# Queries and keys of a decoder layer computed turned, for two batches at a time, with rotary cosines taken from PSUM and a new order of work

**Profiler page.** One profiled execution on the slowest core, in us unless ns is written; L12 is line 12 of the kernel. 1 busy time (PEld: TensorE's weight loads), 2 busy tenths in 40 slices (PEclk: granted clock), 3 DMA queues, 4 the chain that ended last, 5 costly groups with the idle time before them and its releaser, 6 DMA issues. The chain is left out here.

```text
span 966.9 us, 23079 instructions
## 1 busy us (share of the span) xinstructions
PE 870.2 (90%) x6694; PEld 675.8 (70%) x6694; DVE 724.2 (75%) x2124; ACT 701.3 (73%) x2471; POOL 557.8 (58%) x846
## 2 busy tenths in 40 slices
PE   4999999999999999999999897699999759998990
PEld 3777777777777777777777665577777537676760
DVE  3578888888888888888888878878888636754674
ACT  3788888888888888888888876578887525454564
POOL 5665555555555555555555655378886414577761
PEclk9999999999999999999999999899999779998995
DMA  4990000000000000000000000000000141114434
GB/s 130 261 106 10 10 8 8 8 8 8 11 8 8 8 11 11 8 8 8 8 9 10 10 9 11 9 26 27 30 23 18 35 122 34 37 55 140 138 99 131
DMA packets 63299, 39.17 MB, mean 41 GB/s; under 512 B 15904, under 2 KB 60192, under 8 KB 63232
## 3 DMA queue, kind: packets, MB, share of 16 engines
q1 hardware_dynamic: 58688, 28.89, 13.2%
q0 software_dynamic: 4544, 9.45, 2.9%
HBM read 21.51 MB, written 16.81 MB: 40 GB/s over the span
## 5 line engine op out<-in xcount | busy, mean ns | idle before, releaser
L465 ACT ACTIVATE prob<-ps,negmax 128x128 f32<-128x128 f32 x512 | 181.2, 411 | 10.2 <-DVE negmax L584 10.2
L385 POOL TENSOR_TENSOR prob<-prob,recip 128x512 f32<-128x512 f32 x128 | 136.9, 1078 | 43.0 <-DVE recip L589 42.9
L473 ACT ACTIVATE xprob<-ps,xmax 128x128 f32<-128x128 f32 x512 | 144.9, 420 | 21.4 <-DVE xmax L584 21.4
L394 POOL TENSOR_TENSOR qk_sin<-qk,sin_sb 128x128 f32<-128x128 f32 x256 | 115.3, 471 | 57.2 <-ACT qk L452 56.9
L465 ACT ACTIVATION_READ_ACCUMULATOR prob<-ps,negmax 128x1 f32 x512 | 129.4, 253 | 0.0
L584 DVE TENSOR_REDUCE xmax<-ps 128x4 f32<-128x512 f32 x128 | 87.3, 688 | 33.0 <-PE ps L873 32.6
L1518 POOL DMA_INDIRECT answered<-ysb,goes_to x78 | 77.3, 991 | 57.8 <-DVE ysb L1609 42.8
L452 ACT ACTIVATE qk<-ps 128x512 f32<-128x512 f32 x128 | 74.0, 605 | 48.7 <-PE ps L790 48.7
L400 POOL TENSOR_TENSOR qk<-qk_cos,qk_sin 128x256 f32<-128x256 f32 x128 | 94.4, 739 | 20.2 <-DVE qk_cos L593 20.2
L409 POOL TENSOR_TENSOR ve<-mv,eps 128x1 f32<-128x1 f32 x64 | 12.1, 189 | 158.2 <-DVE mv L607 157.7
L788 PE MATMUL ps<-w_lo,xT_hi 128*128 128x512 f32 x192 | 91.7, 478 | 7.4 <-DVE xT_lo L618 7.4
(11 more groups left out here) (211 smaller groups left out, 2243.8 us busy)
## 6 DMA issues: line engine op xcount, KB each, us to landing
xg<-placed SPq DMA_DIRECT2D x8, 528.0 KB, 7.2
yq<-answered SPq DMA_DIRECT2D x8, 512.0 KB, 4.6
placed<-blank_x SPq DMA_DIRECT2D x1, 3008.0 KB, 25.1
xf<-in_x SPq DMA_DIRECT2D x32, 64.0 KB, 1.9
xres<-in_x SPq DMA_DIRECT2D x32, 64.0 KB, 1.8
cx<-in_ctx SPq DMA_DIRECT2D x32, 64.0 KB, 1.8
out_y<-yo SPq DMA_DIRECT2D x8, 256.0 KB, 2.7
placed<-blank_x SPq DMA_DIRECT2D x1, 1984.0 KB, 23.3
```

The source lines that it names most:

```text
L385: nc.gpsimd.tensor_tensor(prob[:, n], prob[:, n], recip[:, n, :, None].broadcast_to([128, 4, S]), ALU.mult).then_inc(normed, 1)
L394: last = nc.gpsimd.tensor_tensor(sines[:, :, side, :], part[:, :, 1 - side, :], table, ALU.mult)
L465: last = nc.scalar.activation(prob[:, n, j, :], bank(name)[:, j * S:(j + 1) * S], ACT.Exp, bias=negmax[:, n, j:j + 1], accum_out=sums[:, n ...
L473: last = nc.scalar.activation(xprob[:, n, g, :], bank(name)[:, g * S:(g + 1) * S], ACT.Exp, bias=xmax[:, n, g:g + 1])
```

**Old kernel.**

- time, median of 3 (from, to): 971.66 us (971.34, 971.72)
- the profiled execution's own time: 968.75 us
- its span: 966.9 us
- TensorE busy (matmuls): 870.2 us, 90% of the span
- TensorE weight loads: 675.8 us, 70%
- VectorE: 724.2 us, 75%
- ScalarE: 701.3 us, 73%
- GpSimd: 557.8 us, 58%

**Reference program.**

```python
def attn(x, W_qkv, W_o):                      # 16 heads, DK = 64, rope_dim = 32
    qkv = jnp.einsum('bsm,qhdm->bqhsd', x, W_qkv)
    qk = qkv[:, :2, :, :, :rope_dim]
    qk_rot = qk * cos + _rotate_half(qk) * sin
    qkv = qkv.at[:, :2, :, :, :rope_dim].set(qk_rot)
    Q, K, V = (qkv[:, 0], qkv[:, 1], qkv[:, 2])
    scores = jnp.where(causal, -jnp.inf, jnp.einsum('bhqd,bhkd->bhqk', Q, K)) / sqrt(DK)
    out = jnp.einsum('bhqk,bhkd->bhqd', jax.nn.softmax(scores, axis=-1), V)
    return jnp.einsum('bsh,dh->bsd', out.transpose(0, 2, 1, 3).reshape(B, S, H * DK), W_o)
x = _layernorm(x + attn(x, W_qkv, W_o))
x = _layernorm(x + xattn(x, ctx, ...))
x = _layernorm(x + (x + experts(x)))
```

**Change tried.** Queries and keys are computed turned: the weights are the stationary operand and the turned x of two batches (256 columns) streams, queries in even slots and keys in odd ones, so features are on the partitions at once. The columns of the weights are put in another order, so that one group of 128 partitions holds 16 features of each of eight heads. The 16 transposes and the four copies after them go. The rotation works on whole 128x512 tiles: ScalarE copies PSUM to `raw`, VectorE multiplies PSUM by the cosines, GpSimd multiplies the copy, halves exchanged, by the sines and adds. The scores of a head are now two products over 32 partitions each in place of one over 64. The products that add the causal mask are issued at the slot's start, apart from the scores. There is a fifth stage (v, the values), so the pipeline has 36 slots in place of 35. All engines' orders and the table of PSUM banks are new. The first load of expert blocks holds 3 blocks in place of 7.

```diff
-AHEAD = 7
+AHEAD = 3
-STAGE = {"f": 0, "k": 1, "a": 2, "c": 3}
+STAGE = {"f": 0, "v": 1, "k": 2, "a": 3, "c": 4}
...
-                def qkv(n):
...
-                    cols = slice(n * COLS, (n + 1) * COLS)
-                    nc.tensor.matmul(dst, xT_hi[:], w_lo[:, cols], start=True, stop=False)
-                    nc.tensor.matmul(dst, xT_lo[:], w_hi[:, cols], start=False, stop=False)
-                    done(f"f.Q{n}", nc.tensor.matmul(dst, xT_hi[:], w_hi[:, cols], start=False, stop=True))
-                def qk_transpose(n):
-                    pe.wait_ge(roped, 4 * f + n + 1)
-                    dst = free(f"f.T{n}")
-                    for j in range(4):
-                        last = transpose(dst[:, j * S:(j + 1) * S],
-                                         qk[:, 8 * n + 2 * j:8 * n + 2 * j + 2, :].rearrange("p h k -> p (h k)"))
-                    done(f"f.T{n}", last)
+                def qk(n):
...
+                    hi, lo = xT_hi[r // 2], xT_lo[r // 2]
+                    for ab in range(2):
+                        at = (8 * p + 2 * n + ab) * S
+                        part = dst[:, 2 * ab * S:2 * (ab + 1) * S]
+                        nc.tensor.matmul(part, w_lo[:, at:at + S], hi[:], start=True, stop=False)
+                        nc.tensor.matmul(part, w_hi[:, at:at + S], lo[:], start=False, stop=False)
+                        last = nc.tensor.matmul(part, w_hi[:, at:at + S], hi[:], start=False, stop=True)
+                    done(f"f.Q{n}", last)
+                def causal_fill(n):
+                    nc.tensor.matmul(free(f"k.S{n}"), identb[:], causal[:].rearrange("p j s -> p (j s)"), start=True, stop=False,
+                                     skip_group_check=True)
...
-                    for j in range(4):
-                        for r in range(2):
-                            rows = slice(64 * r, 64 * r + 64)
-                            last = nc.tensor.matmul(dst[r][:, j * S:(j + 1) * S], qT[q][rows, 4 * u + j, :],
-                                                    kT[q][rows, 4 * u + j, :], start=False, stop=(j == 3),
-                                                    skip_group_check=True)
+                    pe.wait_ge(roped, 4 * (s - p))
+                    pair = (r - 2) % 4 // 2
+                    for g in range(4):
+                        for ab in range(2):
+                            for n in range(4):
+                                rows = slice(32 * n, 32 * n + 32)
+                                last = nc.tensor.matmul(bank(f"k.S{n}")[:, g * S:(g + 1) * S], qR[pair][rows, g, ab, p, :],
+                                                        kR[rows, g, ab, p, :], start=False, stop=(g == 3 and ab == 1), skip_group_check=True)
...
             def rope_sin(s, n):
-                drained(pool, s, f"f.Q{n}")
-                part = qk[:, 8 * n:8 * n + 8, 0:ROPE].rearrange("p h (a i) -> p h a i", a=2)
-                sines = qk_sin[:, 8 * n:8 * n + 8, :].rearrange("p h (a i) -> p h a i", a=2)
-                for side in range(2):
-                    table = sin_sb[:, None, side * ROPE // 2:(side + 1) * ROPE // 2].broadcast_to([128, 8, ROPE // 2])
-                    last = nc.gpsimd.tensor_tensor(sines[:, :, side, :], part[:, :, 1 - side, :], table, ALU.mult)
-                last.then_inc(sin_done, 1)
+                pool.wait_ge(raw_ready, 4 * s + n + 1)
+                wait(pool, roped, 4 * s + n - 1)
+                nc.gpsimd.tensor_tensor(crossed[n % 2][:], raw[n % 2][:, ::-1], sinT[:, :, None, :].broadcast_to([128, 2, 2, S]),
+                                        ALU.mult).then_inc(sin_done, 1)
...
+                nc.gpsimd.tensor_tensor(dst, dst, crossed[n % 2][:], ALU.add).then_inc(roped, 1)
...
-            def rope_cos(s, n):
-                drained(dve, s, f"f.Q{n}")
-                nc.vector.tensor_tensor(qk_cos[:, 8 * n:8 * n + 8, :], qk[:, 8 * n:8 * n + 8, 0:ROPE],
-                                        cos_sb[:, None, :].broadcast_to([128, 8, ROPE]), ALU.mult).then_inc(cos_done, 1)
+            def rope_cos(s, r, n):
+                dst = (kR if r % 2 else qR[r // 2])[:, n]
+                dve.wait_ge(raw_ready, 4 * s + n + 1)
...
+                nc.vector.tensor_tensor(dst.rearrange("p a b s -> p (a b) s"), bank(f"f.Q{n}").rearrange("p (a s) -> p a s", a=4),
+                                        cosT[:, None, :].broadcast_to([128, 4, S]), ALU.mult).then_inc(ring.drained[ring.bank(f"f.Q{n}")], 1)
...
-                    copy(s, "f.T0", qT[p][:, 0:4, :].rearrange("p c s -> p (c s)"))
...
-                    copy(s, "f.T3", kT[p][:, 4:8, :].rearrange("p c s -> p (c s)"))
...
-                    copy(s, "f.T1", qT[p][:, 4:8, :].rearrange("p c s -> p (c s)"))
...
-                    copy(s, "f.T2", kT[p][:, 0:4, :].rearrange("p c s -> p (c s)"))
...
-ROUTE_SLOT = 23
+ROUTE_SLOT = 24
```

More of the change, by code:

```diff
@@ L41, in __init__, with count @@
         self.drained = [sem(f"bank_drained{k}") for k in range(max(banks.values()) + 1)]
-        self.first_full = 3
+        self.first_full = 4
+        self.parity = 0
     def bank(self, name):
         return self.banks[name]
-    def count(self, s, name):
+    def count(self, s, name, back=0):
         mates = [other for other in self.order if self.banks[other] == self.banks[name]]
         if not isinstance(s, int):
-            return s * len(mates) + (self.count(self.first_full, name) - len(mates) * self.first_full)
+            each = len(mates) - sum(other in EVEN for other in mates) // 2
+            base = self.first_full + self.parity
+            return s * each + (self.count(base, name, back) - each * base)
         total = 0
-        for slot in range(s + 1):
-            for other in mates if slot < s else mates[:mates.index(name) + 1]:
-                if 0 <= slot - STAGE[other[0]] < B:
+        for slot in range(s - back + 1):
+            for other in mates if slot < s - back else mates[:mates.index(name) + 1]:
+                if 0 <= slot - STAGE[other[0]] < B and (slot % 2 == 0 or other not in EVEN):
                     total += 1
         return total
-STAGE = {"f": 0, "k": 1, "a": 2, "c": 3}
+EVEN = ("f.XT0", "f.XT1")
+STAGE = {"f": 0, "v": 1, "k": 2, "a": 3, "c": 4}
 def wait(eng, sem, value):
@@ L147, in attention_phase @@
         kb_all = sb("kb_all", [128, B])
-        blank_x = sb("blank_x", [128, D])
-        blank_ends = [sb(f"blank_ends{g}", [128, plan.blocks[g], ROW - D]) for g in range(plan.groups)]
-        blank_i = [sb(f"blank_i{g}", [128, plan.blocks[g]], I32) for g in range(plan.groups)]
         xf = [sb(f"xf{p}", [128, D]) for p in range(2)]
[L154 to L160, removed]
+        xT_hi = [sb(f"xT_hi{i}", [128, 2 * S], F32R) for i in range(2)]
+        xT_lo = [sb(f"xT_lo{i}", [128, 2 * S], F32R) for i in range(2)]
+        raw = [sb(f"raw{i}", [128, 2, 2, S]) for i in range(2)]
+        crossed = [sb(f"crossed{i}", [128, 2, 2, S]) for i in range(2)]
+        qR = [sb(f"qR{i}", [128, 4, 2, 2, S]) for i in range(2)]
+        kR = sb("kR", [128, 4, 2, 2, S])
+        cosT = sb("cosT", [128, S])
+        sinT = sb("sinT", [128, 2, S])
         v = [sb(f"v{p}", [128, H * DK]) for p in range(2)]
@@ L193, in attention_phase @@
         xprobT = sb("xprobT", [128, GRP, XG, S])
+        spare = xprobT[:].rearrange("p a b c -> p (a b c)")
+        blank_x = spare[:, 0:D]
+        ends_at = [D + (ROW - D + 1) * plan.block0[g] for g in range(plan.groups)]
+        blank_ends = [spare[:, at:at + (ROW - D) * plan.blocks[g]].rearrange("p (n d) -> p n d", d=ROW - D) for g, at in enumerate(ends_at)]
+        blank_i = [spare[:, at + (ROW - D) * plan.blocks[g]:at + (ROW - D + 1) * plan.blocks[g]].bitcast(I32)
+                   for g, at in enumerate(ends_at)]
+        turning = [xprob[:, i].rearrange("p g s -> p (g s)")[:, 0:S].rearrange("p (h a i) -> p h a i", h=4, a=2) for i in range(2)]
         xoT = sb("xoT", [128, GRP, S])
@@ L213, in attention_phase @@
         ring = SlotRing(sem, {
[4 rows of a table removed]
[4 rows of a table added]
         w_loaded = sem("w_loaded")
         ident_loaded = sem("ident_loaded")
-        wqkv_loaded = [sem(f"wqkv_loaded{half}") for half in range(2)]
+        wqkv_loaded = [sem(f"wqkv_loaded{third}") for third in range(3)]
+        pads_set = sem("pads_set")
+        pads_made = sem("pads_made")
+        tables_turned = sem("tables_turned")
+        tables_made = sem("tables_made")
         const_ready = sem("const_ready")
@@ L224, in attention_phase @@
         w_hi_ready = sem("w_hi_ready")
-        w_lo_ready = [sem(f"w_lo_ready{half}") for half in range(2)]
+        w_lo_ready = [sem(f"w_lo_ready{third}") for third in range(3)]
         xf_loaded = [sem(f"xf_loaded{p}") for p in range(2)]
@@ L258, in attention_phase, with third, half_in, half_out @@
                  (qm_u8[:], qmask), (kp_u8[:], kpad), (causal_f[:], causal_d), (gsel[:], gsel_d)] + also_loaded
```

(148 more changed lines are left out.)

288 lines of the change are left out of this document (134 added, 154 removed), and 8 rows, old and new, of the table ring.

**Estimate beforehand.** TensorE, busy 345.6 of 360 us, was taken to set the attention pipeline's pace. Saving 0.9 us over some 30 full slots (27 us), less about 8 and 2 us, gave 17 us less: 954 us, range 920 to 984.

**Outcome.** Run time went up by 3.4%.

The changed kernel takes 1003.35 us (median of 9 runs, 1000.66 to 1008.99), the kernel before 971.17 us (10 runs in all): 1.034 times as long when fast executions are compared, with a 95% interval of 1.0317 to 1.0363. The profiled execution of it spans 1001.0 us, 34.1 us more than before.

The account below looks back on a forecast made before the run.

Parts of the forecast that it names:

- 0.9 us saved in each of 30 full slots: Attention pipeline: 0.6 us a slot of TensorE work and 0.3 us of its idle time saved, together 27 us.
- 8 us for filling and draining the fifth stage: Attention pipeline's start and end: the added fifth stage gives back about 8 us of the saving.
- 2 us for the shorter first load of expert blocks: Expert blocks: their shorter first load gives back perhaps 2 us of the saving.
- what the forecast gave for the 16 transposes: TensorE in each slot: removing 16 transposes of about 0.11 us saves about 1.8 us.
- the forecast charged 0.9 us: TensorE's scores in each slot: 64 passes cost 0.9 us more, the middle between about 2 and 3.8 us in all.
- it charged 0.3 us for weight loads: TensorE's query and key products: 24 of 256 columns replace 12 of 512, adding 0.3 us a slot at weight loads.
- 0.3 us a slot less of it: TensorE's waits: earlier causal products and rotation remove about 0.3 us of its 0.9 us idle a slot.
- the case that the scores kept their old step and the 256-column products waited for weights: Strongest slower way: score step stays 0.06 us, TensorE saves nothing, fifth stage paid in full, 983 us; chance of slower 0.27.
- GpSimd by its busy share in full slots: Attention pipeline: GpSimd has room for larger sines and sums; no time was charged for them.

**Why the prediction was wrong.**

The forecast was 954 us with a range of 920 to 984, 17 us less than before. The time is 1003.35 us, 32 us more. Its sum was 0.9 us saved in each of 30 full slots, 27 us, less 8 us for filling and draining the fifth stage and 2 us for the shorter first load of expert blocks. The full slot was foreseen rightly. What failed is the price of the start, and the loop and the sends stood in the sum with nothing.

Right: that TensorE would save work and the full slot would get shorter by 0.9 us. The slot went from 22.5 us to between 21.35 and 21.62, and TensorE's busy time for four slots from 88.2 of 90.0 us to 81.5 of 88.8, 1.7 us a slot less, about what the forecast gave for the 16 transposes. The terms set against it were not due: 64 score passes over 32 rows take 2.07 us against 2 x 1.16 us for 32 passes over 64 rows, where the forecast charged 0.9 us, and 256-column products follow at 0.12 us, half the step of 512 columns, where it charged 0.3 us for weight loads. TensorE was busy 345.6 of 360 us before and 326.7 after: part of what it saved became waiting, where the forecast had counted on 0.3 us a slot less of it. The forecast gave a slower kernel a chance of 0.27, above all for the case that the scores kept their old step and the 256-column products waited for weights. The kernel is slower, but not in that way: neither happened.

Not contradicted: the 2 us for the shorter first load of expert blocks. From the last attention output to the end the kernel takes 215.0 us, and took 212.3. No run changed the load alone.

Wrong, and the main cause: "a fifth stage gives back about 8 us in filling and draining", that is, costs 8 us of the saving. Filling alone costs 22.9 us. The first attention output is read at 63.21 us instead of 40.35. Before the first scores, queries of two batches and then their keys are made and rotated, each in a slot of its own, and GpSimd takes sixteen steps of about 1.28 us for it, 20.5 us, from 21.12 to 43.01 us. In the kernel before, one batch's rotation was enough, from 13.20 to 21.20 us. In a full slot these steps run beside other batches' work; in the first two there is little. The forecast weighed GpSimd by its busy share in full slots, where it has room, and took the 8 us from no row. With the sine products of these two slots moved to VectorE, the first output came 6.9 us earlier; in a kernel that also had the preparation of weights and constants moved behind the first rotation, the wait for them put one slot later, and the loop and the sends mended as told below, it came at 54.38 us, 8.8 us earlier. Of the 14.0 us that remain against the kernel before, 12.6 lie ahead of the first scores (35.99 us against 23.42). What holds them there was not taken apart.

One possible part of it is TensorE's clock. Up to the first attention output its granted clock was 1.00 before, 0.81 in the changed kernel and 0.91 in the kernel with all these repairs. In the changed kernel the first 64 score passes took 3.80 us at a granted clock of 0.50, the lower of its two levels (1.2 and 2.4 GHz), after 4.1 us in which TensorE waited for the last rotation sum; in a full slot they take 2.07. Over the slots with sends the clock was 0.97 before and 0.91 after. No run separates what the clock cost from the waits beside it.

Missing from the sum, the loop: the changed kernel's body has four slots instead of two, since buffers now go round in four. Its instructions are brought in anew on each turn (50 instruction packets from 240 to 450 us, none in the kernel before), and at each of the three jumps back TensorE stands for 1.7 to 2.2 us and VectorE for 2.8 to 3.0. Every fourth interval is 24.5 to 25.2 us instead of 21.4. With all slots written out, the kernel took 993.28 us, 10 us less. The kernel before with four slots in its loop took 972.05 us, no more than with two, and brought in nothing from 240 us up to its loop's last slot. The Trainium skill, "Runtime: NRT & Kernel Launch", section "Instruction fetch mechanics", says that a taken branch whose target lies outside the window of instructions held on chip must wait for a DMA of that page. The trace agrees, with about 2 us of standing and instruction packets on each turn. Why this body is brought in anew and the other is not, by its size or by the new orders, no run shows.

Missing from the sum, the sends: in the six intervals that hold GpSimd's indirect sends the change loses 16.3 us. GpSimd's last rotation sum ended 5.1 us ahead of the moments (mean and variance) for the next slot's first normalisation and now ends 0.1 us behind them, so four sends of 1.27 us now stand ahead of the standard deviation for which VectorE and then TensorE wait. Issued behind it, they let the kernel take 995.93 us, 7.4 us less, and 10.0 of the 16.3 us are back; the other 6.3 were not taken apart. Moving GpSimd's sine products in these slots to VectorE gained nothing (1002.91 us): its sums then waited for VectorE, and the sends stood in the same place.

Mis-sized: the forecast multiplied its saving by 30 full slots. Only 21 intervals are of that kind; in the four with routing TensorE is busy for 0.84 of the time before and 0.79 after, and they grew by 3.3 us. Over the 21 intervals the changed kernel without its loop gains 22.6 us (447.1 against 469.8), 1.08 us each.

Together: the start, the loop and the sends outweigh the shorter slot. With the repairs made together the kernel takes 974.31 us, 1.0045 times the kernel before (1.0021 to 1.007). In its profile the 21 full slots gain 22.5 us, and the start loses 14.0, the slots with sends 6.0, those with routing 2.9 and the end 2.8. So the gain of the turned products is real, and a longer start takes back more than half of it.

**What to carry to other kernels.**

A stage added to a pipeline is priced at the start of the trace, not by its busy share: add up, engine by engine, what must run in a row before the first result, with the steps' own durations. When a change makes the loop's body longer, look for instruction packets inside the loop: they tell whether it is brought in anew on each turn, and the jump back may then cost what a shorter body's did not. And before the end of an engine's work in a slot moves, look at what stands next in its queue: here four sends that had fitted into a gap came to stand ahead of a value that everyone waited for.

**What the runs showed of the hardware that was not expected.**

Sixty-four passes of 128 columns over 32 rows each, on four row groups in turn, take 2.07 us, 0.03 us a pass, half of the 0.06 us that the passes over 64 rows take on two row groups in the kernel before (16 in 1.16 us).

One VectorE operation from SBUF to SBUF stretches beside GpSimd. The three uses of one normalising line in the changed kernel (shortest, median and longest, in ns):

```profile
L671 DVE TENSOR_SCALAR x1c<-y,mv,rstd x32: 335/345/348, 65.1 to 787.8; 128x128 f32<-128x128 f32 x32
L671 DVE TENSOR_SCALAR x<-y,mv,rstd x32: 332/1290/1305, 98.3 to 817.4; 128x128 f32<-128x128 f32 x32
L671 DVE TENSOR_SCALAR x_all<-y,mv,rstd x32: 334/1309/1319, 99.5 to 817.6; 128x128 f32<-128x128 f32 x16, 128x128 f32 x16
```

The first runs while GpSimd has nothing, the other two mostly beside its rotation steps, and then each takes about as long as such a step (1.28 us). In the kernel before, where they mostly run while GpSimd has nothing, both have a median of 0.34 us. The cosine products, which read PSUM, stay at 0.68 us beside the same steps. It costs VectorE about 1.9 us in each full slot of the changed kernel; what it costs the slot was not tried. The Trainium skill, "GPSIMD Engine Reference", section "Specifications", says that GpSimd shares its SBUF interfaces with VectorE and that VectorE's instructions in a 2-port mode or with two SBUF inputs contend. The trace agrees, with 0.345 us against 1.29; that this operation runs in such a mode no run shows.
